# Fewer early clears, stacks issued from two queues, and modulation products between the first qkv blocks

## The edit

- `EARLY_CLEAR` goes from 9 to 3: SyncE issues three clears at the front, ScalarE fourteen, in steps 0 to 26.
- Batch 0's second stack is issued by ScalarE, at the end of its work on `qk_turn1`; SyncE keeps all other stacks. `stack1` of batch 0 moves from step -19 to -20, and with it `SETTLE` from -13 to -14 and SyncE's load of the projection weight.
- The late modulation products are made half behind `qkv0` and half behind `qkv1` of batch 0, and no longer behind `qk_turn1`. The filler products ahead of `qk_turn0` and `qk_turn1` of batch 0 go.
- ScalarE copies each half behind the matching `qk_turn`; VectorE finishes them directly behind `qk_turn1` of batch 0.
- One constant fill (`fixed(1, 1, 0)`) moves from batch 0's `qkv1` to batch 1's `h_turn`.

```diff
--- before.py
+++ after.py
@@ -62,7 +62,7 @@
 FRONT_AT = {"stats": -30, "norm": -29, "h_turn": -26, "qkv0": -25, "qk_turn0": -22, "qkv1": -22, "qk_turn1": -19,
             "stack0": -20, "stack1": -15}
 FRONT_FIRST = {"stats": -28, "norm": -28, "h_turn": -26, "qkv0": -24, "qk_turn0": -23, "qkv1": -22, "qk_turn1": -20,
-               "stack0": -20, "stack1": -19}
+               "stack0": -20, "stack1": -20}
 FRONT_SECOND = {"stats": -39, "norm": -36, "h_turn": -35, "qkv0": -31, "qk_turn0": -28, "qkv1": -27, "qk_turn1": -26,
                 "stack0": -25, "stack1": -20}
 MAXIMA = -13
@@ -84,7 +84,7 @@
 WARM_START = 8
 WARM_STEP = 1
 WARM_BLOCKS = 2
-WARM_AT = {("qkv0", 0): 6, ("qk_turn0", 0): 4, ("qk_turn1", 0): 4, ("qkv0", 1): 8, ("qk_turn0", 1): 4,
+WARM_AT = {("qkv0", 0): 6, ("qkv0", 1): 8, ("qk_turn0", 1): 4,
            ("qk_turn1", 1): 7}
 JOBS = STEPS * B + 4
 
@@ -120,7 +120,7 @@
 PADS = -(-XS_TILES // PAD)
 
 
-EARLY_CLEAR = 9
+EARLY_CLEAR = 3
 CLEAR_AT = range(0, 2 * (PADS - EARLY_CLEAR), 2)
 
 
@@ -379,6 +379,19 @@
             queue.dma_start(xs[lo * P:(lo + tiles) * P, :].rearrange("(j p) n -> p j n", p=P),
                             padrow.unsqueeze(1).to_broadcast([P, tiles, ROW])).then_inc(S["xs_clear"], 16)
 
+        def stack(queue, b, c):
+
+            queue.wait_ge(S["t_free"], T_TURN["front", "qk_turn1", b] + 1)
+            if b < 2:
+                queue.wait_ge(fixed_sem[b], 4)
+            if b >= 2:
+
+                queue.wait_ge(S["st_full"], HEADS * (b - 2) + PAIRS * (c + 1))
+            for j, which, order in ((c, 0, Q_STACK), (2 + c, 1, K_STACK)):
+                for s, part in enumerate(order):
+                    queue.dma_start(unit(which, b, c)[STACK_AT[s]:P:SPREAD, :].bitcast(F32),
+                                    qk_p[part][:, j * T:(j + 1) * T].bitcast(F32)).then_inc(stack_sem[b % 2][c], 16)
+
         block = ctx.enter_context(nc.Block())
 
         @block.sync
@@ -417,25 +430,12 @@
                 src, dst, _ = part_views(n)
                 sp.dma_start(dst, src).then_inc(S[f"ld_part{n % 2}"], 16)
 
-            def stack(b, c):
-
-                sp.wait_ge(S["t_free"], T_TURN["front", "qk_turn1", b] + 1)
-                if b < 2:
-                    sp.wait_ge(fixed_sem[b], 4)
-                if b >= 2:
-
-                    sp.wait_ge(S["st_full"], HEADS * (b - 2) + PAIRS * (c + 1))
-                for j, which, order in ((c, 0, Q_STACK), (2 + c, 1, K_STACK)):
-                    for s, part in enumerate(order):
-                        sp.dma_start(unit(which, b, c)[STACK_AT[s]:P:SPREAD, :].bitcast(F32),
-                                     qk_p[part][:, j * T:(j + 1) * T].bitcast(F32)).then_inc(stack_sem[b % 2][c], 16)
-
             for step in STEPS_ALL:
                 for stage, name, b in pieces(step):
                     if name == "stack0":
-                        stack(b, 0)
-                    if name == "stack1":
-                        stack(b, 1)
+                        stack(sp, b, 0)
+                    if name == "stack1" and b:
+                        stack(sp, b, 1)
                     if name == "settle":
                         load_part(0)
                     if (stage, name, b) == ("front", "stack1", 0):
@@ -605,6 +605,7 @@
                         act.wait_ge(S["t_free"], T_TURN[key] + 1)
                         nc.scalar.copy(h_p[0][:, :], hf).then_inc(S["h_hi"], 1)
                         if b == 1:
+                            fixed(1, 1, 0)
                             fixed(0, 1, 1)
                             fixed(1, 1, 1)
                     if name in ("qkv0", "qkv1"):
@@ -616,8 +617,8 @@
                             act.wait_ge(S["vones_ready"], 1)
                         nc.scalar.copy(V[:, b % VBUF, t, :, 0:D], BB[:, 0:C].rearrange("p (h d) -> p h d", h=HEADS))\
                           .then_inc(S["b_free"], 1)
-                        if b == 0:
-                            fixed(t, 1, 0)
+                        if b == t == 0:
+                            fixed(0, 1, 0)
                     if name in ("qk_turn0", "qk_turn1"):
                         t = int(name[-1])
                         if b and t == 0:
@@ -625,12 +626,11 @@
                                 act.wait_ge(stack_sem[(b - 1) % 2][c], 16 * 6 * ((b - 1) // 2 + 1))
                         nc.scalar.copy(qk_p[0][:, :].rearrange("p (j q) -> p j q", j=4)[:, :, t * P:(t + 1) * P],
                                        TB[:, :].rearrange("p (j q) -> p j q", j=4)).then_inc(S["qk_hi"], 1)
+                        if b == 0:
+                            act.wait_ge(S["mod_done"], t + 1)
+                            nc.scalar.copy(mod4[:, 2 * C * t:2 * C * (t + 1)], ST[t][0:B, :]).then_inc(S["mod_copied"], 1)
                         if key == ("front", "qk_turn1", 0):
-
-                            for j in range(2):
-                                act.wait_ge(S["mod_done"], j + 1)
-                                nc.scalar.copy(mod4[:, 2 * C * j:2 * C * (j + 1)], ST[j][0:B, :])\
-                                  .then_inc(S["mod_copied"], 1)
+                            stack(act, 0, 1)
                     if name in ("m_turn0", "m_turn1"):
                         c = int(name[-1])
                         if b:
@@ -916,8 +916,8 @@
                         dve.wait_ge(S["qk_hi"], TILES * b + t + 1)
                         hi, lo = (w[:, :].rearrange("p (j q) -> p j q", j=4)[:, :, t * P:(t + 1) * P] for w in qk_p)
                         low(lo, TB[:, :].rearrange("p (j q) -> p j q", j=4), hi).then_inc(S["t_free"], 1)
-                    if (stage, name, b) == ("front", "stack1", 0):
-                        later_modulations()
+                        if key == ("front", "qk_turn1", 0):
+                            later_modulations()
                     if name == "settle":
                         later_weights()
                     if name in ("m_turn0", "m_turn1"):
@@ -1040,13 +1040,12 @@
                              stop=(k == KC - 1))
             last.then_inc(S["modt_full"], 1)
 
-            def later_modulations():
+            def later_modulations(j):
                 pe.wait_ge(S["ld_wmod_late"], 16)
-                for j in range(2):
-                    for k in range(KC):
-                        last = M(ST[j][0:B, :], csilu[:, k, :], wstage[:, k, 2 * C * j:2 * C * (j + 1)],
-                                 start=(k == 0), stop=(k == KC - 1))
-                    last.then_inc(S["mod_done"], 1)
+                for k in range(KC):
+                    last = M(ST[j][0:B, :], csilu[:, k, :], wstage[:, k, 2 * C * j:2 * C * (j + 1)],
+                             start=(k == 0), stop=(k == KC - 1))
+                last.then_inc(S["mod_done"], 1)
 
             def take(turn, free, key):
 
@@ -1137,13 +1136,13 @@
                     three(A[:, :], lhs, rhs, KC).then_inc(S["a_full"], 1)
                     three(BB[:, 0:C], lhs, lambda part, k: wqkv_p[part][:, k * 3 * C + 2 * C:(k + 1) * 3 * C], KC)\
                         .then_inc(S["b_full"], 1)
+                    if b == 0:
+                        later_modulations(t)
                 if name in ("qk_turn0", "qk_turn1"):
                     pe.wait_ge(S["rope_added"], 2 * (TILES * b + int(name[-1]) + 1))
                     for j in range(4):
                         last = TR(TB[:, j * P:(j + 1) * P], ra[:, j * P:(j + 1) * P], ident_f[:, :])
                     last.then_inc(S["t_full"], 1)
-                    if key == ("front", "qk_turn1", 0):
-                        later_modulations()
 
             def back(name, b):
                 if name in ("y_turn0", "y_turn1"):
```

## What the kernel has to compute

```python
mod = (silu(c) @ wmod).reshape(4, 6, 1, 256)
sa, ca, ga, sb, cb, gb = (mod[:, i] for i in range(6))
ga = (2 * (ga >= 0) - 1) * maximum(abs(ga), 0.25)      # gb likewise
h = layernorm(x) * (1 + ca) + sa                       # x: 4 x 256 x 256, f32
x = x + ga * attention(h)    # 16 heads of 16, rope on q and k, causal softmax, projection
h = layernorm(x) * (1 + cb) + sb
x = x + gb * ffn(h)          # 8 experts of width 176, top 2 of softmax(h @ gate.T), + a shared expert of 352
return x
```

## Baseline

| what | value |
|---|---|
| median of 3 runs | 287.82 us (287.61 to 288.91) |
| the profiled execution | 288.28 us, span 286.5 us |
| PE busy | 227.9 us (80%) |
| DVE busy | 195.7 us (68%) |
| ACT busy | 123.5 us (43%) |
| POOL busy | 71.8 us (25%) |
| first attention exp starts (timeline) | 52.44 us |
| DMA, mean of the span | 130 GB/s |

### One profiled run, no edit

One profiled execution on the slowest core, in us unless ns is written; L12 is line 12 of the kernel. 1 busy time (PEld: TensorE's weight loads), 2 busy tenths in 40 slices (PEclk: granted clock), 3 DMA queues, 4 the chain that ended last, 5 costly groups with the idle time before them and its releaser, 6 DMA issues.

```text
span 286.5 us, 5529 instructions
## 1 busy us (share of the span) xinstructions
PE 227.9 (80%) x1709; PEld 187.4 (65%) x1709; DVE 195.7 (68%) x566; ACT 123.5 (43%) x288; POOL 71.8 (25%) x90
## 2 busy tenths in 40 slices
PE   6988686959977997599869476987988999999600
PEld 2552454838855885477637255877978999999500
DVE  6674857674868797867644548868769777775356
ACT  4344622433554454346335434364543556555200
POOL 6021110011110110051002400453412454444472
PEclk9999995697999999899979957895999999999955
DMA  6999723873594015422302311251352243421093
GB/s 192 362 336 336 199 69 111 257 219 113 158 244 152 0 30 155 148 77 63 121 2 72 102 61 53 69 143 34 107 161 78 78 126 114 121 71 34 12 317 113
DMA packets 29973, 37.33 MB, mean 130 GB/s; under 512 B 4067, under 2 KB 24804, under 8 KB 29946
## 3 DMA queue, kind: packets, MB, share of 16 engines
q1 hardware_dynamic: 24234, 28.89, 34.5%
q0 software_dynamic: 1872, 4.23, 4.2%
q10 hardware_dynamic: 3840, 3.86, 4.1%
HBM read 16.60 MB, written 14.86 MB: 110 GB/s over the span
## 4 chain that ended last, share of the span: by engine, by line
PE 47%; DVE 22%; DMA 9%; issue 8%; SPq 5%; POOL 4%; ACT 4%; POOLq 0%; ACTq 0%; DVEq 0%
PE ST L1060 9%; PE A L1060 5%; SPq L430 4%; PE Y L1060 4%; PE Y L1113 3%; DVE rowmax L864 3%; PE TB L1060 3%; PE SQ L1099 3%; PE BB L1060 2%; POOL xs L511 2%; PE SQ L1238 2%; PE ST L1080 2%; PE SQ L1095 2%; DMA rows<-ys 2%; PE ST L1029 2%
## 5 line engine op out<-in xcount | busy, mean ns | idle before, releaser
L864 DVE TENSOR_REDUCE rowmax<-SQ 128x2 f32<-128x256 f32 (+1 forms) x64 | 34.5, 551 | 13.6 <-PE SQ L1099 13.4
L595 ACT ACTIVATE PR<-ST 128x384 f32<-128x384 f32 x64 | 31.0, 491 | 28.3 <-PE ST L1080 27.7
L1099 PE MATMUL SQ<-arena_lo,arena_hi 126*128 126x256 f32 (+1 forms) x128 | 30.9, 331 | 0.0
L548 POOL DMA_INDIRECT ys<-V,target x23 | 22.4, 973 | 26.6 <-DVE target L1012 22.7
L1080 PE MATMUL ST<-arena_hi,arena_lo 128*128 128x256 f32 (+1 forms) x128 | 28.1, 302 | 0.0
L511 POOL DMA_INDIRECT xs<-rows,slot x16 | 16.6, 1037 | 42.7 <-DVE slot L831 39.1
L1095 PE MATMUL SQ<-mask_b,ident_b 128*128 128x256 bf16 x64 | 19.5, 304 | 7.0 <-DVE rowmax L864 3.9
L674 ACT ACTIVATE ra<-ST 128x176 f32<-128x176 f32 x39 | 12.4, 318 | 27.3 <-PE ST L1060 27.3
L523 POOL TENSOR_TENSOR ra<-ra,rb 128x256 f32<-128x256 f32 x8 | 7.8, 970 | 60.6 <-DVE rb L909 60.6
L1099 PEld LDWEIGHTS SQ<-arena_lo,arena_hi 126*128 126x128 f32 x128 | 22.3, 218 | 0.1
L1080 PEld LDWEIGHTS ST<-arena_hi,arena_lo 128*128 128x128 f32 x128 | 20.4, 200 | 1.0
(11 more groups left out here) (239 smaller groups left out, 668.1 us busy)
## 6 DMA issues: line engine op xcount, KB each, us to landing
wstage<-in_w SPq DMA_DIRECT2D x14, 352.0 KB
xs<-gb_bc SPq DMA_DIRECT2D x9, 520.0 KB, 9.2
xs<-gb_bc ACTq DMA_DIRECT2D x7, 520.0 KB, 4.2
PR<-xs SPq DMA_DIRECT2D x19, 130.0 KB, 2.1
arena_hi<-qk_hi SPq DMA_DIRECT2D x16, 128.0 KB, 3.2
arena_lo<-qk_hi SPq DMA_DIRECT2D x16, 128.0 KB, 3.0
spread<-mods SPq DMA_DIRECT2D x4, 384.0 KB, 3.7
wstage<-in_wmod SPq DMA_DIRECT2D x1, 1024.0 KB, 7.1
```

Of the source, the lines that this page charges most:

```text
L548: G.indirect_dma_start(out=ys[:, :], out_offset=bass.IndirectOffsetOnAxis(ap=target[:, j % XR:j % XR + 1], axis=0), in_=yrow[:, j % YR, :] ...
L595: nc.scalar.activation(PR[:, n % PSLOTS, :], ST[n % 2][:, 0:3 * P], ACT.Exp, scale=D ** -0.5)\
L864: VE.tensor_reduce(rowmax[:, t, col:col + 2], src, AX.X, ALU.max).then_inc(S["sq_free"], 1)
L1099: last = M(bk[:, e, 0:(t + 1) * P], unit(0, b, c)[0:Q_ROWS, at + t * P:at + (t + 1) * P], unit(1, b, c)[0:Q_ROWS, at:at + (t + 1) * P], st ...
```

## Timing with the edit

The kernel now needs 2.2% more time.

| kernel | median | runs |
|---|---|---|
| before, on the same chip | 288.37 us | 287.61 to 289.47 |
| after | 294.66 us | 293.67 to 296.49 |

The change makes the kernel slower: ratio 1.0223, 95% interval 1.0181 to 1.0265, about 6.3 us. The profiled executions (spans 286.5 and 292.8 us) differ by the same 6.3 us.

A forecast was written before the change was run, and what follows sets the result against it. The prediction took handoffs, with no engine saturated, to set the first 50 us. It counted the front 0 to 0.8 us later and clears 0 to 0.3 us, forecasting 288.1 us, range 285.6 to 290.2.

The forecast's parts named there:

- the price of the clears: In attention, six more clears on ScalarE: 2.3 us of issue over six steps, same total bytes, costing 0 to 0.3 us.
- The front: First 50 us, before attention: gains and losses there were summed to 0 to 0.8 us later, within 0.5%.
- the turn of batch 1: On TensorE at the front: starts at about 25 instead of 26.95, two microseconds sooner, with late modulation products in earlier gaps.
- the gate arithmetic: On VectorE, 3.4 us moved ahead of batch 1's modulation, from near 24.9 to near 28.3, using up the earlier turn's gain.
- the split of the modulated h: On ScalarE at the front: estimated to end at about 29.9, where the first constant fill had started at 29.28.
- its fills: On ScalarE behind the split of h: three constant fills of 1.90 us instead of two, leaving ScalarE free at about 35.6.
- the weight's wait: Projection weight's 3.77 us wait ahead of 37.12 goes; worth 0.9 us, about given back by first row maximum and second qkv.
- The warning in the prediction: Strongest way to slower: TensorE idles near 35 to 38 us, clock falls earlier, attention starts 2 us later: 290.0 us.

## Looking back

### Why the prediction was wrong

The prediction was no change, 288.1 us with a range of 285.6 to 290.2; the kernel took 294.66 us, 2.2% more than before.

**The main cause.** Clears that were moved from the front into attention are in flight just when batch 2's q and k are being copied by DMA into their stacked layout, and step 20 of attention waits for that copy. In the changed kernel three full clears of 520 KB are issued from 77.77 to 82.72 us, where the kernel before had a single small one of 130 KB; TensorE's wait for the copy grew from 1.64 to 4.87 us, the time between the exps of steps 19 and 20 from 2.96 to 7.20 us. With only the number of early clears changed from nine to three, and nothing else, the kernel took 293.5 us, and the kernel before 288.60 in the same series (ratio 1.0170, 1.0138 to 1.0202), 4.9 us, while the whole change cost 6.3. With the changed kernel's clears kept out of steps 13 to 19, and three early ones all the same, it took 291.41 us against 289.84 (ratio 1.0046, 1.0012 to 1.0081), and the wait was 0.82 us. In between, the time from the copy's first issue to its first use grew with the bytes: 6.2 us with none, 6.7 to 7.0 with 130 KB, 7.9 with 520, 9.3 with 1040, 10.4 and 10.5 with 1560. A part of that time is the issuing itself: SyncE took 3.9 us over the copy's six issues before and 6.0 in the changed kernel, and from the end of the last issue to the first use it took 2.8 and 4.4 us.

**The step that failed: the price of the clears.** The prediction priced six more clears by their issue on ScalarE (2.3 us over six steps, of which 0 to 0.3 us was to be felt) and by the total of bytes, which doesn't change. That term measured 4.9 us with nothing else changed. ScalarE's issues were indeed harmless: 0.38 us each, and the exps of steps 17 to 19 follow their forerunners at the same distances as before (0.78, 1.65 and 0.77 us). What was missed is whose data the same DMA engines carry in those steps. It could be read in the trace of the kernel before: from 75 to 90 us the DMA share was 0.93, and TensorE already waited 1.64 us for the copy with one small clear ahead of it; from 90 to 110 us the share was 0.09. The Trainium skill, in "DMA: Bandwidth & Descriptors", section "Issuing engines are not separate DMA queues", says that DMAs started by the scalar, sync or gpsimd engine run on the same 16 DMA engines and interleave. The traces agree: the clears come from ScalarE's queue and the delayed copy from SyncE's.

**The size of the stall.** The wait grew by 3.2 us, but the gap between the two exps by 4.2. Some 0.5 us more had gone at step 16, where TensorE waited 0.89 us instead of 0.38 for the DMA of a row of maxima, that is for the same engines. The 1.0 us by which the gap grew more than the wait lies between TensorE's first product with the copy and the exp of step 20: 1.36 us before, at a granted clock of 1.00, and 2.37 us after the longer wait, at 0.50 (the lower of its two levels, 1.2 GHz against 2.4), with TensorE busy throughout in both.

**The front: its order was right, its cost was too small.** The prediction had the turn of batch 1 some two microseconds sooner (24.71 against 26.95), the gate arithmetic in front of the modulation eating that up (it ended at 27.95), the split of the modulated h ending near 29.9 (30.37), ScalarE through its fills near 35.6 (35.77), and the weight's wait of 3.77 us gone without a gain. All of this came. What it summed this up to, 0 to 0.8 us, was too little by the medians, though the lower ends of the intervals don't exclude it in the second of two cases: with the new front and nine early clears as before, the kernel took 291.35 us against 288.60 (ratio 1.0097, 1.0050 to 1.0144), and with the second stack issued by SyncE again as well 291.21 us against 289.84 (ratio 1.0044, 1.0006 to 1.0082). That the changed kernel's first exp started at 52.38 against 52.44 was in part luck: in the five other profiles with the new front it started at 52.65 to 54.86 us, in the one other with the old front at 51.63.

Two things in the traces were left out of that sum. ScalarE issues six DMAs of batch 0's second stack ahead of the split of h (the input of batch 1's qkv), so that split started 0.89 us after VectorE had ended the modulation, where it had taken 0.12. And TensorE, whose products had been moved forward and whose turn came sooner, then stood idle for 3.96 us ahead of batch 1's first qkv, where it had stood for 0.72. After that the twelve products of that qkv took 4.20 us instead of 2.39. In each of the six kernels with the new front the granted clock of TensorE from 30 to 36 us is 0.50 to 0.81; in the two with the old front it is 1.00. The warning in the prediction, that TensorE would idle without filler, its clock fall and attention start 2 us later, was right in kind, but the idle time came at 27 and not at 35 us. It came from the order of the work rather than from the two filler blocks that had gone, in whose places the moved products stand, 1.88 us for each 1.03. The new front loses time without ScalarE's issues too, and the low clock may be what costs it; that is not shown, as no run put filler into that gap.

**What stays open.** In the profiled executions 4.5 of the 6.3 us are lost by the end of attention and 1.8 in the expert stage behind it, whose code the change doesn't touch. From the last exp to the last scatter of expert rows it takes 109.4 us in the one profile of the kernel before and 110.2 to 111.1 in those of the seven others, whatever part of the change they hold. With one profile each, its cause stays open.

### What to carry to other kernels

When a bulk transfer that nobody waits for is moved, look up which transfer somebody does wait for in the stretch it goes to, and price it by the extra bytes ahead of that one, not by its issue. Here each full clear of 520 KB beside the copy cost 1.2 to 1.7 us of delay (6.21 us with none, 7.90, 9.25 and 10.44 with one, two and three), and some 10 us later the DMA engines were 9% busy in the kernel before. Check also that pieces of a series are of one size: the small last one stood, in the kernel before, at just the delicate place, and changing the number of early ones pushed it away.

### What was not expected of the hardware

Issues took longer where much was in flight: a stack's DMA takes SyncE 0.60 us as a rule, and 1.33 and 1.17 at 77.88 and 82.73 beside ScalarE's clears, while the clears' own issues took SyncE 1.48 us each at the front (nine in a row) and ScalarE 0.38. What sets the length of an issue was not tested. Splitting batch 0's stacks over two queues gave less than it seems from the count: ScalarE's six issues took from 24.68 to 29.64, 5.0 us, beside SyncE's six from 24.68 to 29.90, where SyncE alone had needed 3.9 us for its first six (24.87 to 28.75) and had both stacks issued at 33.53. And TensorE's granted clock differed at one place of the program between kernels whose instructions there were the same (from 44 to 52 us 0.52 before and 0.69 with three early clears alone). That may be a part of why single profiles of this kernel differ in stages that an edit doesn't touch, which is not shown.
